# Order of the low-part subtractions and the maxima on VectorE in a fused cross-attention and feed-forward kernel

**Profiler page.** The page is one execution under the profiler, slowest core; times in us unless marked ns, Lnnn a source line. Parts: engine busy times, 40 slices in busy tenths (PEclk is TensorE's granted clock), DMA queues, the critical chain, the costliest instruction groups (busy, mean ns, idle before and its releaser), DMA issues.

```text
span 1449.6 us, 23501 instructions
## 1 busy us (share of the span) xinstructions
PE 1385.0 (96%) x7972; PEld 776.5 (54%) x7972; DVE 705.0 (49%) x972; ACT 627.9 (43%) x760; POOL 989.2 (68%) x498
## 2 busy tenths in 40 slices
PE   7999999999999999999999999999988997999998
PEld 3345555545545454555455555555544645877876
DVE  5445554545454455445454545455546264444542
ACT  4334445444544444454444445444543342233242
POOL 1027889889988888898899788988988765110100
PEclk9999999999999999999999999999999997999999
DMA  5240001000100010010001000100050220102000
GB/s 149 76 138 1 16 16 46 17 16 16 53 16 16 24 47 16 16 46 16 16 16 48 16 16 16 52 17 16 16 157 15 74 74 23 59 14 73 0 15 14
DMA packets 55012, 53.95 MB, mean 37 GB/s; under 512 B 13746, under 2 KB 41333, under 8 KB 54901
## 3 DMA queue, kind: packets, MB, share of 16 engines
q1 hardware_dynamic: 54900, 52.50, 11.7%
HBM read 34.79 MB, written 17.56 MB: 36 GB/s over the span
## 4 chain that ended last, share of the span: by engine, by line
PE 82%; ACT 8%; DVE 3%; issue 2%; POOL 2%; DMA 1%; SPq 1%; ACTq 0%; DVEq 0%; POOLq 0%
PE ps_o L1336 25%; PE ps_s L1323 19%; ACT prob L817 7%; PE ps_x L1425 7%; PE ps_x L1203 7%; PE ps_s L1425 4%; PE ps_o L1256 4%; PE ps_s L1203 3%; PE ps_s L1387 3%; POOL acc L648 2%; PE ps_o L1273 2%; PE ps_s L1189 2%; PE ps_o L1245 2%; PE ps_o L1247 2%; PE ps_s L1191 1%
## 5 line engine op out<-in xcount | busy, mean ns | idle before, releaser
L648 POOL TENSOR_TENSOR acc<-acc,prob 128x1024 f32<-128x1024 f32 x352 | 838.3, 2381 | 104.4 <-ACT prob L817 78.2
L969 DVE TENSOR_REDUCE mxh<-ps_x 128x2 f32<-128x804 f32 x408 | 406.9, 997 | 525.8 <-PE ps_x L1203 525.7
L817 ACT ACTIVATE prob<-ps_s,keybias 128x1024 f32<-128x1024 f32 x416 | 441.3, 1111 | 290.5 <-PE ps_s L1323 289.5
L1336 PE MATMUL ps_o<-prob,vp 128*64 128x512 f32 x1664 | 405.7, 609 | 1.5 <-DMA vp<-v_scratch 1.5
L1336 PEld LDWEIGHTS ps_o<-prob,vp 128*64 128x64 f32 x1664 | 101.6, 137 | 176.3 <-issue 148.7
L1203 PE MATMUL ps_x<-kh,qh 64*128 64x402 f32 x816 | 164.4, 398 | 13.3 <-DVE mxh L969 9.2
L1203 PEld LDWEIGHTS ps_x<-kh,qh 64*128 64x128 f32 x816 | 77.6, 186 | 169.1 <-issue 87.4
L648 POOL TENSOR_TENSOR acc<-prob 128x1024 f32<-128x1024 f32 x32 | 76.0, 2376 | 134.9 <-issue 89.9
L1323 PE MATMUL ps_s<-shift,one_sel 64*128 64x512 f32 x832 | 165.5, 392 | 0.0
L1323 PE MATMUL ps_s<-ql,kh 64*128 64x512 f32 x832 | 165.4, 392 | 0.0
L1323 PE MATMUL ps_s<-qh,kh 64*128 64x512 f32 x832 | 165.2, 392 | 0.0
(11 more groups left out here) (149 smaller groups left out, 1205.1 us busy)
## 6 DMA issues: line engine op xcount, KB each, us to landing
rb<-r_scratch SPq DMA_DIRECT2D x64, 128.0 KB, 3.0
o_scratch<-o_sb SPq DMA_DIRECT2D x32, 256.0 KB, 2.1
otb<-o_scratch SPq DMA_DIRECT2D x4, 2048.0 KB, 7.9
v_scratch<-vsb SPq DMA_DIRECT2D x13, 512.0 KB, 3.2
vp<-v_scratch SPq DMA_DIRECT2D x8, 832.0 KB, 5.1
xs<-in_x SPq DMA_DIRECT2D x4, 512.0 KB, 7.2
xres<-in_x SPq DMA_DIRECT2D x1, 2048.0 KB, 12.9
out<-obuf SPq DMA_DIRECT2D x8, 256.0 KB, 2.1
```

What stands on the lines that cost most here:

```text
L648: gp.tensor_tensor(a, so_far, term, ALU.add).then_inc(sums_p, 1)
L817: act.activation(prob[:, slot(u, s), :, :], ps_s[s % S_BUFS][:, :, :], ACT.Exp, bias=keybias[:, kt:kt + 1], scale=SCALE).then_inc(p_made, 1)
L969: dve.reduce_max(mxh[:, :, qt, quarter], ps[:, :, 0:MXW], AX.X).then_inc(x_free, 1)
L1336: last = pe.matmul(ps_o[qb % 2][rows(g), :], vp[u][:, kt, rows(g)], prob[:, slot(u, s), g, :], start=(kt == 0), stop=(kt == KT - 1))
```

**Old kernel.**

| what | value |
|---|---|
| median of 3 runs | 1453.09 us (1451.42 to 1456.56) |
| profiled execution | 1451.42 us, span 1449.6 us |
| TensorE busy | 1385.0 us, 96% |
| VectorE busy | 705.0 us, 49% |
| ScalarE busy | 627.9 us, 43% |
| GpSimd busy | 989.2 us, 68% |
| TensorE matmuls waiting for VectorE's maxima, from 92 to 1190 us | 9.2 us, 3 times, longest 4.6 |
| TensorE matmuls waiting for ScalarE's exponentials ahead of bank jobs | 13.8 us, 72 times |

**Computes.**

```python
def attention(x, context):
    q, (k, v) = layer_norm(x) @ Wq, split(context @ Wkv)
    k, v = concat(null_k, k), concat(null_v, v)
    attn = softmax(q k^T / 8)                    # per head, 2048 x 1602
    return layer_norm((attn @ v) @ Wout) * g_out
x = x + attention(layernorm(x), context)
h = concat(y, -y) with y = layernorm(x)          # then three dense layers of +-1 weights
x = x + s2 * (2 relu(s1 * (2 relu(s0 * h @ W0)) @ W1)) @ W2
```

**Modification.** In VectorE's queue, the subtractions that belong to the spare jobs of a cycle move from the next cycle (behind its "pre" maxima, ahead of its "post" maxima) to the end of their own cycle, behind its "post" and "bank" maxima and ahead of the reciprocals of that cycle and of the next "pre" maxima.

```diff
                 for c in range(CYCLES):
-                    for j, job in plan[c]["pre"]:
-                        maxima(j, job, pair, ps_x)
-                    for j, job in plan[c - 1]["spare"] if c else []:
+                    for where in ("pre", "post", "bank"):
+                        for j, job in plan[c][where]:
+                            maxima(j, job, pair, ps_s[0] if where == "bank" else ps_x)
+                    for j, i in plan[c]["C"]:
+                        statistics_of_block_0(i, j)
+                    for j, job in plan[c]["spare"]:
                         if job[0] == "K":
                             rest_of_keys(job[2], j, pair)
                         elif job[0] == "Q":
                             rest_of_queries(job[2], j, pair)
-                    for j, job in plan[c]["post"]:
-                        maxima(j, job, pair, ps_x)
-                    for j, job in plan[c]["bank"]:
-                        maxima(j, job, pair, ps_s[0])
-                    for j, i in plan[c]["C"]:
-                        statistics_of_block_0(i, j)
```

**Forecast.** TensorE was taken to bound the attention stage; a head pair loses 0.2 + 3 x 0.03 + 3 x 0.2 + 0.4 = 1.3 us, seven pairs 9 us, so 1453.1 becomes 1462; predicted 1461.5 us, range 1455.5 to 1467.

**Effect.** New time over old: 1.0102, so slower.

The changed kernel takes 1468.16 us (median of 4 runs, 1467.57 to 1469.38) against 1452.89 us (4 runs) before: 15.3 us more, ratio 1.0102, 95% interval [1.0083, 1.0122]. The forecast was 1461.5 us with 1455.5 to 1467: slower as forecast, by nearly twice as much.

The account below looks back on a forecast made before the run.

Parts of the forecast that it names:

- What bounds, and which way: Attention stage: TensorE, busy 96% of the span, pays each lost slot in full; a later ps_x hand-back slows it; slower 0.80.
- No gain from the earlier kl and ql: In TensorE's waits: no row names kl or ql, so their earlier end releases nobody and gives nothing back.
- The self-wait: Between the subtraction's end and the pre reduce: VectorE's wait for its own semaphore, taken as about 0.05 us.
- The restart of TensorE: Post matmuls without a bank job behind: no restart term in the forecast, which took 0.2 us (K) and 0.4 us (Q).
- The cover by the bank job: Where a bank job follows: its matmuls already waited for ScalarE until 0.17 us behind the post matmuls' end, hiding that much.
- The reciprocal of cycle 11: Ahead of the pre reduce behind one Q job: no term in the forecast, which took 0.2 us for that job.

**Why the prediction was right about the direction and short by half in size.**

The main cause of the measured outcome: TensorE writes row maxima twice a cycle into the same buffer ps_x, first the "pre" pair of matmuls and then the "post" pair, and the post pair cannot start before VectorE has reduced the pre pair. The change put ScalarE's copy, the 0.6 to 0.7 us subtraction, and VectorE's wait for the end of that subtraction, with the signal behind it that passes the PSUM bank ps_o back to TensorE, in front of that reduce. TensorE, the engine that sets the time, then stood for VectorE 59 times instead of 3, and the kernel took 15.3 us more. The traces place 16.6 of the 17.3 us of added span at the 56 jobs that project keys (K) or queries (Q).

- **What bounds, and which way: right.** The prediction said that TensorE pays for a late hand-back of ps_x and that nothing gives it back. VectorE's own load is no part of it: with every subtraction doubled at the old place the time stayed (ratio 1.0002), at the new place the doubling cost some 32 us more by the traces and 36 by the ratios. VectorE is busy 49% of the span before and 48% after. The Trainium skill, "Perfetto Trace Analysis", section "Optimizing Scalar/DVE Operations", speaks of this case: Scalar or Vector work that isn't saturated can still cause gaps on other engines. The traces agree: at 48% busy VectorE made TensorE wait 59 times, 28.5 us in all.
- **No gain from the earlier kl and ql: right.** No matmul of either trace waits for them.
- **The self-wait: the step that failed.** The prediction took about 0.05 us for VectorE's own semaphore, between the end of the subtraction and the start of the reduce. It is 0.24 us of idle time on average, and it takes away the 0.09 us by which VectorE's next instruction otherwise overlaps the end of the one before: 0.33 us in front of 56 pre reduces. The post matmuls came 0.41 us late behind a K job with a bank job (the third maxima job of a cycle) behind it, where 0.2 was forecast, and 0.56 to 0.59 behind three of the four Q jobs, not 0.4. With only the wait and the pass of ps_o behind it put back behind the next pre reduce the kernel took 1.0031 times the time of before instead of 1.0102; this one term is the larger part of the whole loss, 0.7 of 1.0%.
- **Why 0.24 and not 0.05: more than the wait stands there.** A bare wait for its own semaphore costs VectorE little. Before the change and after it, the reduce that ends a block's maxima is followed by such a wait and nothing else, 32 times, and each time the next instruction starts 0.03 us behind its end (behind the multiply of line 1029 of the kernel before too, so it is not a matter of the reduce):

```profile
724.99 1.00 DVE L969 TENSOR_REDUCE mxh<-ps_x 128x2 f32<-128x804 f32 x1 [1.83 <-PE ps_x L1203]
...
726.02 0.19 DVE L974 TENSOR_REDUCE mx<-mxh 128x8 f32<-128x32 f32 x1
```

  Behind the subtraction come the wait, the pass of ps_o, and an instruction that belongs to the reduce's own wait (line 968). VectorE's queue takes them in order, so the last two run only after the subtraction's end (721.35 in the Q job of cycle 12: pass at 721.40, the instruction of line 968 at 721.51, reduce at 721.59). With the wait and the pass put back behind the reduce, that instruction ran while the subtraction was still busy. In the changed kernel the idle time is 0.14 us where only the wait and the pass stand between (3 times), 0.21 to 0.24 with the third instruction too (44 times) and 0.32 with one more (9 times). No run moved the pass without the wait, so how the 0.24 us divide is read from the traces and not tried. The Trainium skill, "VectorE: DVE Perf Modes", section "The DRAIN you can't avoid", has eight copies take the same 13.88 us with a semaphore after each and with one after the last, and concludes that the semaphore costs nothing extra. Here an instruction behind a bare wait for its predecessor starts 0.12 us later than one without (0.03 us of idle time against 0.09 of overlap), and one behind all three instructions 0.33 us later, so for the waiting side this measurement decides.
- **The restart of TensorE: left out.** Where no bank job follows and the post matmuls come after a gap, the value products follow their start by 0.38 us, not 0.28 (post at 670.40 and value products at 670.78, against 660.80 and 661.08 before). That adds 0.1: a K job then cost 0.55 and a Q job 0.68, against 0.2 and 0.4 forecast. Where a bank job follows, its matmuls start 0.29 behind the post matmuls in spite of the gap, and this term is absent. Why the two differ is not shown. With only these two jobs of each pair moved the kernel took 9.3 us more than before.
- **The cover by the bank job: right in kind, larger than taken.** Where a bank job follows, TensorE stood anyway for ScalarE's exponential. The prediction counted 0.17 us of it. The traces show 0.33 us hidden: the bank matmuls now start 0.29 us behind the start of the post matmuls and not 0.52, as the wait for ScalarE is gone (such waits fall from 72 to 36), and the value products start 0.28 behind the bank matmuls and not 0.38. This kept the K jobs with a bank at 0.07 us.
- **The reciprocal of cycle 11: overlooked.** VectorE's small reciprocal (0.20 us) stood ahead of one Q job's subtraction and now stands between it and the pre reduce. Its start waits for the subtraction (six times, 1.9 us in all), and this job's post matmuls come 0.75 us late, the other Q jobs' 0.57: the job costs 0.43 and not 0.25. That makes about 1.3 us of the whole by the traces; it was not tried by itself.

In sum, a pair was forecast to lose 1.3 us and lost 2.36 by the traces. As an estimate from the numbers above, the self-wait adds 8 x 0.19 = 1.5 us to a pair's forecast, the later start of the value products 2 x 0.1, the reciprocal 0.2, and the larger cover takes 6 x 0.16 = 1.0 back: 2.2 us.

**What to carry to other kernels.**

Before moving work in the queue of an engine that is half idle, write down the next thing it has to hand to the engine that sets the time, and put nothing that waits for a third engine in front of that: here the slack was 0.65 us ahead of the hand-over and more than a whole subtraction behind it. Count a wait for the engine's own semaphore together with the queue instructions that cannot run until it is over (a third of a microsecond here, of which the bare wait is about 0.12), and place it, with the release that it guards, behind the urgent instruction. Where the slack is 0.65 us and the reduce starts 1.2 us later (Q job of cycle 12), an error of 0.2 us in a term that repeats 56 times is what decides the size.

**What the hardware showed that was not expected.**

- Two instructions of VectorE with no wait between them overlap by 0.09 us (subtraction at 712.83 for 0.69, reduce at 713.43). With a bare wait for the first one's own semaphore 0.03 us of idle time stand between them (32 times before the change), and with a semaphore increment and an instruction of the next one's own wait behind that wait 0.21 to 0.24.
- A post pair of matmuls that starts after a gap holds back value products behind it by 0.38 us, without a gap by 0.28; a bank pair behind it starts after 0.29 in spite of the gap (42 times). The mean granted clock is 0.99 in both kernels.
